# Moving the row trips of node group 0 ahead of the extra loop, and the last row trip and last tail loads one node group earlier, in a graph-attention and expert kernel

## The diff under test

Three things move. The two trips of node group 0 are issued between the loop over the rest and the extra loop, and the wait for the late trip's stores moves from ahead of the rest loop to behind these two trips. The last of the 60 trips is issued ahead of group 30's slot gathers instead of group 31's. The loads for groups 28 to 31 are issued by SP behind the trips of group 29 instead of those of group 30. The number of gathers, stores and loads stays as it was.

```diff
 def issued_before(n):
-    ahead = lambda i: min(ALL_TRIPS, trips_before(i) + 1) if i >= 0 else MIDDLE
+    ahead = lambda i: min(ALL_TRIPS, trips_before(i) + 1 + (i >= NODE_GROUPS - 2)) if i >= 0 else MIDDLE
     return ahead(n) - ahead(n - 1)
...
                 for trip in islice(trips, issued_before(n)):
                     store_rows(trip, beside)
-                if k == RING - 2:
+                if k == RING - 2 - (sg == NODE_GROUPS // RING - 1):
                     if n < RING:
...
             with pool.Fori(0, late_trips) as i:
                 gather_late_rows(i)
-            pool.wait_ge(late_stored, 16 + late_trips * 16)
-            settled(pool)
 
             steps = rest_steps(pool)
             first = pool.value_load(rest_steps_i[0:1, 1:2], min_val=0, max_val=REST_KEYS - 1)
             with pool.Fori(0, steps) as i:
                 fetch_rest(i, first)
 
+            trips = iter(range(MIDDLE, ALL_TRIPS))
+            for trip in islice(trips, issued_before(0)):
+                gather_rows(trip)
+            pool.wait_ge(late_stored, 16 + late_trips * 16)
+            settled(pool)
             for h in range(2):
                 pool.wait_ge(rows_stored[h], runs_before(h, EARLY_TRIPS) * 16)
             with pool.Fori(0, extra_list_steps(pool)) as i:
...
             pool.wait_ge(S["slot_idx_ready"], 1)
-            trips = iter(range(MIDDLE, ALL_TRIPS))
             for n in range(NODE_GROUPS):
                 h = n % 2
-                for trip in islice(trips, issued_before(n)):
-                    gather_rows(trip)
+                if n:
+                    for trip in islice(trips, issued_before(n)):
+                        gather_rows(trip)
```

## What the kernel has to compute

```python
src = jnp.concatenate([edge_index[0], loops])
dst = jnp.concatenate([edge_index[1], loops])
e = jax.nn.leaky_relu(a_src[src] + a_dst[dst], negative_slope=0.2)
e_max = jax.ops.segment_max(e, dst, num_segments=M)
ee = jnp.exp(e - e_max[dst])
denom = jax.ops.segment_sum(ee, dst, num_segments=M)
alpha = ee / (denom[dst] + 1e-16)
msg = h[src] * alpha[:, :, None]
agg = jax.ops.segment_sum(msg, dst, num_segments=M).reshape(M, HEADS * NUM_EXPERTS) + b_gat
scores = _layernorm(agg, ln_gamma, ln_beta).reshape(M, HEADS, NUM_EXPERTS).mean(1)
topk_s, topk_i = jax.lax.top_k(scores, TOP_K)     # of each node's 4 experts
w = jax.nn.softmax(topk_s, axis=-1)
out = out + g[..., None] * (hh @ W2[ei] + b2[ei])  # g: weight of expert ei
```

## Baseline

| what | before |
|---|---|
| time, median of 3 runs | 2297.92 us (2296.99 to 2298.97) |
| span of the profiled execution | 2297.5 us |
| DVE busy | 1594.7 us (69%) |
| POOL busy | 1212.5 us (53%) |
| PE busy | 1086.1 us (47%) |
| ACT busy | 762.8 us (33%) |
| POOL, gathers of rows, L519 | 1026 gathers, 993 ns each |
| POOL, gathers of slots, L616 | 64 gathers of the groups of one parity, 956 ns each |
| POOL busy in 1500 to 2200 us | 75.6 to 75.9 us of each 100 |
| DVE busy in 1500 to 2200 us | 59.5 to 65.3 us of each 100 |

### Profiler output for the unedited kernel

One profiled execution on the slowest core, in us unless ns is written; L12 is line 12 of the kernel. 1 busy time (PEld: TensorE's weight loads), 2 busy tenths in 40 slices (PEclk: granted clock), 3 DMA queues, 4 the chain that ended last, 5 costly groups with the idle time before them and its releaser, 6 DMA issues. The chain is left out here.

```text
span 2297.5 us, 16425 instructions
## 1 busy us (share of the span) xinstructions
PE 1086.1 (47%) x4821; PEld 479.8 (21%) x4821; DVE 1594.7 (69%) x3100; ACT 762.8 (33%) x1260; POOL 1212.5 (53%) x1233
## 2 busy tenths in 40 slices
PE   3897878778678887000700102433342425333330
PEld 1233343334533333000300001111111112111110
DVE  6999999995726999999209504364758384747658
ACT  4664846535345554000300002222232324222221
POOL 2000000000066777777777764777777777777771
PEclk8898878787589999555855556766676768676665
DMA  8202031021454322111221611344453535363543
GB/s 297 115 1 74 1 8 38 1 8 39 47 57 110 79 71 71 14 15 29 48 41 29 43 16 41 98 144 121 121 176 85 165 92 176 72 187 73 169 113 100
DMA packets 185735, 182.76 MB, mean 80 GB/s; under 512 B 81580, under 2 KB 164462, under 8 KB 176046
## 3 DMA queue, kind: packets, MB, share of 16 engines
q1 hardware_dynamic: 99262, 88.84, 14.4%
q0 software_dynamic: 43936, 47.85, 12.4%
q10 hardware_dynamic: 42448, 45.04, 6.4%
HBM read 105.23 MB, written 76.40 MB: 79 GB/s over the span
## 5 line engine op out<-in xcount | busy, mean ns | idle before, releaser
L519 POOL DMA_INDIRECT KC<-node_dram,KB x1026 | 1018.4, 993 | 938.8 <-DMA node_dram<-node_out 626.3
L740 PE MATMUL hidden_out<-XT,W 128*128 128x512 f32 x512 | 291.3, 675 | 540.8 <-ACT ARENA_A L956 539.9
L745 PE MATMUL hidden_out<-ARENA_A,W 128*128 128x512 f32 x512 | 264.7, 642 | 24.9 <-ACT ARENA_A L956 24.9
L956 ACT ACTIVATE ARENA_A<-hidden_out,b1c 128x512 f32<-128x512 f32 x256 | 174.2, 687 | 294.5 <-PE hidden_out L740 293.9
L740 PEld LDWEIGHTS hidden_out<-XT,W 128*128 128x128 f32 x512 | 97.3, 211 | 689.5 <-ACT ARENA_A L956 570.1
L1523 DVE TENSOR_TENSOR KB<-XG,MB 128x3072 bf16<-128x3072 f32 x20 | 67.1, 3354 | 163.5 <-DMA XG<-rest_dram,win_i 100.7
L1649 DVE TENSOR_SCALAR KB<-MB 128x16 f32<-128x16 f32 (+1 forms) x33 | 5.7, 172 | 238.3 <-DMA KC<-payload,slot_idx 126.8
L1800 DVE SCALAR_TENSOR_TENSOR XG<-XT,KB,XG 128x128 f32<-128x128 f32 x512 | 144.3, 347 | 14.9 <-DMA XT<-ye_dram 11.2
L959 ACT ACTIVATE ARENA_A<-hidden_out,b2c 128x512 f32<-128x512 f32 x128 | 87.9, 687 | 185.5 <-PE hidden_out L745 185.5
L1026 ACT ACTIVATE TA<-KB 128x400 f32<-128x400 f32 x32 | 16.2, 507 | 373.3 <-DVE KB L1656 373.2
L745 PEld LDWEIGHTS hidden_out<-ARENA_A,W 128*128 128x128 f32 x512 | 98.3, 207 | 182.4 <-ACT ARENA_A L956 103.1
(11 more groups left out here) (401 smaller groups left out, 2232.0 us busy)
## 6 DMA issues: line engine op xcount, KB each, us to landing
ye_dram<-ARENA_D ACTq DMA_DIRECT2D x32, 1024.0 KB, 4.0
XT<-ye_dram SPq DMA_DIRECT2D x32, 1024.0 KB, 13.5
KC<-node_dram,KB POOLq DMA_INDIRECT x1026
payload<-XT SPq DMA_DIRECT2D x1, 11520.0 KB
payload<-KC SPq DMA_DIRECT2D x115, 90.0 KB, 1.8
XG<-x_dram SPq DMA_DIRECT2D x32, 256.0 KB, 11.3
out_dram<-XG ACTq DMA_DIRECT2D x32, 256.0 KB, 3.4
KA<-in_L_ffn_edge_index_dram SPq DMA_DIRECT2D x1, 2048.0 KB, 9.0
```

The source lines that it names most:

```text
L519: pool.indirect_dma_start(row_buf[h][:, t, :], None, node_dram, bass.IndirectOffsetOnAxis(ap=KB[:, col:col + 1].bitcast(I32), axis=0)).the ...
L740: last = pe.matmul(PF[i % 2][:, :], W1[:, m // 2, (m % 2) * P:(m % 2) * P + P], XT[:, n * CHUNK:(n + 1) * CHUNK], start=True, stop=True)
L745: last = pe.matmul(PF[i % 2][:, :], W2[:, 2 * m + kk, :], HH[:, 2 * m + kk, :], start=kk == 0, stop=kk == 1)
L956: act.activation(HH[:, m, :], PF[i % 2][:, :], ACT.Gelu, bias=b1c[:, m:m + 1]).then_inc(S["hid_out"], 1)
```

## Forecast, written ahead of the run

The prediction took POOL to set the pace from the extra loop to the end, with DVE having slack. Its sum was 2297.9 - 8.2 (start) - 1.8 (end) = 2288 us, range 2280 to 2296.

## On the chip

Change in run time: -0.37%.

| | before | after |
|---|---|---|
| median of 5 runs | 2297.92 us (2296.99 to 2301.03) | 2289.48 us (2288.02 to 2292.92) |
| ratio to before | | 0.9963, 95% interval 0.9951 to 0.9976 |
| span of the profiled execution | 2297.5 us | 2287.7 us |
| POOL busy | 1212.5 us | 1213.5 us |
| DVE busy | 1594.7 us | 1594.4 us |

The kernel is faster by 0.24 to 0.49%, 8.4 us by the medians where 10 us were forecast; the time lies in the range. Busy times stayed; what went are waits.

The account below looks back on a forecast made before the run.

Parts of the forecast that it names:

- a term for the start: At group 0's slots, which wait for the extra loop's end on DVE: about 8.2 us gained, not 22.5.
- POOL sets the pace: From the extra loop to the end, POOL's gathers follow every 1.25 us, so a start saved at group 0 reaches the end.
- The end of the change gives 1.8 us: Near group 30: DVE's tail-load wait goes, 4.7 us better, but SP's fourth load may delay the last trip; 1.8 us gain.
- The strongest way to the other side: Last trip held 15.59 us by SP and loads: group 30 about 11 us later, about 2301 us; slower given 0.07.

## Looking back

### Why the prediction was right

The main cause: POOL, which issues gathers without a pause from group 0's slots until the last row trip near the end, now starts on group 0's slots 5.0 us earlier, counted from the end of the late trip's gathers, because 18 row gathers fill time in which it stood idle; and what it gains there reaches the end. With the start of the change alone the kernel took 0.9967 of the time before (0.9955 to 0.998), with all of it 0.9963, and with its end alone 0.9994 (0.9985 to 1.0003), which is no measurable difference.

By the traces the start gives 5.0 us and the end about 2 us, together some 7 us. The medians give 8.4 us, and the interval of the ratio, 0.24 to 0.49%, is 5.5 to 11.3 us, so these agree. The forecast gain was 10.0 us, with a term for the start that was 3.2 us too large; that the total came out only 1.5 us off (2289.48 us for 2288) is partly the noise of the times, that is, luck.

1. *POOL sets the pace, so a start saved at group 0 reaches the end.* Held up to the last groups. With group 1's two trips put ahead as well, into the 15.44 us that POOL still idles there, group 29's slots came 15.0 us earlier than in the change, and the kernel took 0.9912 of the time before. Of those 15.0 us, 11.4 us reached the end; the rest went into a wait for a row buffer near the end, which grew from 3.16 to 7.02 us.

2. *Not 22.5 us are gained at the start but what is left when group 0's slots must wait for DVE's end of the extra loop: 8.2 us.* The mechanism held: the wait shows as 15.44 us on POOL. The size was off; this is the mis-sized term. From the end of the late gathers to group 0's slots it took 57.3 us before and 52.3 us after, so 5.0 us. The prediction let the gathers of the extra loop stay where they were; measured from the late gathers they came 2.4 us later (29.7 to 32.2 us), since 18 row gathers at 1.25 us from start to start should have taken 22.5 us and took 26.7 (1376.71 to 1403.40): three of them took 2.02 us instead of 0.94, and three more 1.22 to 1.35. Another 0.7 us lie between the end of DVE's loop at 1422.82 and POOL's first slot gather at 1423.54, which the prediction took as one moment.

3. *What slowed the gathers.* Three DVE operations of 2.29 us on 128 x 2048 f32, two SBUF inputs each, ran from 1386.59 to 1393.54, and the gathers issued during each took 2.02 us instead of 0.94 and ended 0.82 us after it (1388.88 and 1389.70, 1391.21 and 1392.03, 1393.54 and 1394.36). With these operations cut to 0.29 us the gathers went back to 0.94, and group 0's slots came 3.4 us earlier. The rest row's transfer and the row stores were issued as before in that kernel, so they were not the cause. The Trainium skill, page "SBUF — State Buffer", section "Who interferes with whom", says that a DVE instruction with two SBUF inputs contends with a GpSimd instruction that reads SBUF; the trace agrees, by 2.02 against 0.94 us; these gathers read their row numbers from `KB` in SBUF. The same section infers that `tensor_tensor` leaves descriptor generation alone; for these indirect gathers the measurement says otherwise, and it decides.

4. *The end of the change gives 1.8 us.* Held as far as the traces tell: the stretch from group 29's slots to the end became 1.3 us shorter without the start (96.9 to 95.6) and 2.2 us with it (96.6 to 94.4), while kernels with the same end differ there by 0.3 us (96.9 and 96.6) and by 0.8 us (94.4 and 93.6, with short DVE operations in the rest loop). The times alone do not tell it from nothing. It is a difference of two larger effects, as the prediction had it. The earlier loads remove DVE's wait for them, and the earlier last trip puts nine gathers ahead of group 30's slots, for which DVE then waits 8.65 us. Run apart they show their sizes: with the loads early and the last trip in its old place the kernel took 0.9926 of the time before, better than the change; with the trip early and the loads in their old place it took 1.002 (1.0011 to 1.0029), slower than before, as the loads then go out behind three trips and DVE waits 19.74 us.

5. *The strongest way to the other side: SP, held by its fourth load, keeps the last trip from its buffer as long as 15.59 us, 2301 us.* The hold is there (SP stands until 2217.07 for the last chunk's store, and issues its next row store at 2218.19), but POOL lost only 3.16 us by it. With the end alone it lost 4.29 us, and with two more trips ahead 7.02.

What is not explained: from group 0's slots to the end, the start alone was 1.8 us shorter than before with the same order of work. Most of it lies ahead of group 29's slots, where kernels with the same start and order took between 769.7 and 772.2 us, so it is within what one trace differs from another.

### What to carry to other kernels

Where one engine issues without a pause almost to the end, look for its last idle stretch ahead of that and fill it with work that needs nothing from the wait; then look at which wait takes its place, since that one, not the work moved, sizes the gain. Moving a prefetch earlier and moving a producer's work earlier are two changes: here, beside the moved start, the prefetch alone (the earlier loads) took 10.9 us off the stretch from group 29's slots to the end (96.6 to 85.7), and the producer's move (the earlier last trip) put 8.7 of them back (94.4) by standing in front of the consumer that came next. The move that helps is better tried without the other one. Before costing moved gathers at their mean time, see what the other engines do in the stretch that they move into.

### What the runs showed of the hardware

That DVE operations lengthen POOL's indirect gathers could have been read in the trace of before, where the same three shapes run in an earlier stretch (timeline of before, POOL and DVE):

```profile
1312.34 2.29 DVE L1628 TENSOR_TENSOR ARENA_Y<-XG,KC 128x2048 f32<-128x2048 f32 x1
1312.70 2.75 POOL L519 DMA_INDIRECT KC<-node_dram,KB  x1 [0.30 <-issue]
1314.67 2.29 DVE L1629 TENSOR_TENSOR KB<-last_row,KC 128x2048 f32<-128x2048 f32 x1
1315.76 2.02 POOL L519 DMA_INDIRECT KC<-node_dram,KB  x1 [0.31 <-issue]
```

Every lengthened row gather of the change's rest loop, and those above, ends 0.82 us after the end of the DVE operation that ran when it started (1312.34 + 2.29 + 0.82 = 1315.45 = 1312.70 + 2.75). Over the whole trace of before this is the common case and not a law: of the 131 row and slot gathers that took over 1.1 us, 111 end 0.79 to 0.85 us after such an operation. The rest loop after the change also shows which operations do it:

```profile
1381.62 0.69 DVE L1700 TENSOR_TENSOR KC<-MB,KC 128x512 f32<-128x512 f32 x1
1381.98 0.94 POOL L519 DMA_INDIRECT KC<-node_dram,KB  x1 [0.30 <-issue]
...
1383.07 0.69 DVE L1702 TENSOR_TENSOR KC<-KC 128x512 f32<-128x512 f32 x1
1383.23 1.35 POOL L519 DMA_INDIRECT KC<-node_dram,KB  x1 [0.30 <-issue]
```

The operation at 1383.07 reads both inputs from SBUF, and the gather beside it took 1.35 us (1383.07 + 0.69 + 0.82 = 1384.58); the one at 1381.62, as long, reads one of its inputs from `MB`, which lies in PSUM, and the gather beside it took its usual 0.94. The node groups bear this out: in the trace of before, 44 gathers began during a product of 128 x 1600 f32 (1.82 us) that reads one input from `TA`, which also lies in PSUM, and none took more than 0.95 us. Two inputs are not always needed, though: in the change's trace a `TENSOR_SCALAR` on 128 x 1792 f32 with one input, `KA` in SBUF, ran from 1267.19 for 1.09 us, and the gather issued at 1267.28 took 1.82 us. Which one-input operations do this was not tested.

DVE's operations did not grow: the three long ones took 2.29 us with gathers beside them, and 2.29 us in the rest loop of before, where POOL was idle.
